# A fused RWKV and mixture-of-experts kernel: pair four's first norm beside the first routing, VectorE's weight differences moved, POOL released behind `h_lo`, its second statistics on ScalarE

## The chip, the cores and the metric

One core of one Trainium2 chip. The time is device microseconds (us) of one execution, median of several; lower is better. The engines are TensorE (PE in the profile), VectorE (DVE), ScalarE (ACT), GpSimd (POOL) and SyncE (SP), which issues most DMAs. Each works through its own instructions in order, and they meet at semaphores.

## What is computed

The input `x` has 16 sequences of 128 tokens with 256 channels. Two layers follow each other:

```python
x = x + tanh(g_xattn) * wkv(time_decay, time_first, layernorm(x), ctx)   # k = layernorm(x), v = ctx
x = x + tanh(g_ffn) * moe(layernorm(x))
```

`wkv` is a decaying sum along time: per channel and step, `y = (a + e^(u+k) v) / (b + e^(u+k))`, with running sums `a` and `b` that decay by `e^w` and take in `e^k v` and `e^k`. `moe` has 32 experts of 96 hidden units each; a softmax over `x @ gate_weight.T` picks 8 experts per token, weights under 0.05 are dropped, and the result is the sum over experts of `c_e * (silu(x Wg) * (x Wu)) Wd`.

## The kernel before

**Tiling.** Two sequences form a pair (256 tokens); eight pairs, numbered one to eight in this text and p = 0 to 7 in the code. Four sequences form a group of 512 tokens, g = 0 to 3. The experts' hidden units are cut across experts into 24 slices `j` of 128 rows (four of each expert). A unit `n = 24 g + j` is one slice for one group; `down(n)` adds its product to `ps_acc`. Of the first eight units the projections are made per pair: projection `d` (0 to 7) covers two units and one pair, from 8 on `d` is the unit.

**Precision.** Weights, normalised tokens and hidden values are split into an f16 high and low part, so a product takes three matmuls (`project`, L880 to L886; `down`, L950). `w_hi` is made by ScalarE (`weight_high`), `w_lo` by POOL for nine slices (`POOL_LOWS`), by TensorE and ScalarE for 2 to 4 (`PE_LOWS`), and by VectorE (`dve_weight_low`) for the others. The f32 weights pass through a ring of four (`w_stage`); the load of slice j waits for `w_lo` of slice j - 4.

**What a pair needs.** Statistics of `x` (`dve_stats1` on VectorE, or `act_sums1` and `act_squares1` on ScalarE), POOL's power for the reciprocal deviation (`pool_scale1`), the norm on ScalarE (`act_norm1`), transposes to keys (`pe_keys`), their exponential (`act_exp`), products with the context (`dve_values`), two scans, sums, two reciprocals (`dve_inverse`), the mix and the residual (`dve_residual`) on VectorE. Then TensorE transposes the result back (`pe_natural`), second statistics (`dve_stats2` or `act_stats2`), `pool_scale2`, `act_norm2`, `pe_normalised`, `act_x_high` and `dve_x_low`. A group's logits (`pe_logits`) go through `dve_route_logits`, `act_route_exp`, `dve_route_weights`, `dve_route_spread`, `pe_comb` and `act_comb` to the weights `comb`, by which `dve_h` multiplies the hidden values. `act_high` and `dve_low` split these into `h_hi` and `h_lo`.

**Order.** It is written out by hand. After a start without a loop, every engine runs a loop over m from -8 to 95. In step m TensorE makes the projections of unit m + 6 and `down(m)`; VectorE the product of projection m + 6 (`dve_prod`, L671), `dve_low(m + 1)` (L519), perhaps one `dve_weight_low` (L664) and a piece of a pair's work, and `dve_h(m + 3)` (L678). `pair_at(m, two, even, odd)` returns the pair whose piece falls on this step. For pair four, p = 3, the start is base -6: keys and exponential at m = 2, values at 3, scans at 6 and 7, sums at 8, reciprocals at 9 and 10, residual at 11, natural form at 13. Pair three's first scan comes before the loop's units (m = -6), the rest from m = 2 on, its reciprocals at 3 and 4. POOL subtracts slices 11, 12, 18 and 19 beside those four reciprocals; the semaphore `sums_ready`, raised in `dve_inverse` (L611), lets it.

ScalarE's functions Exp and Silu lie in different tables; a change of function between them costs a table load. Pair four's keys go to the bank `ps_h`, which logits, `comb`'s transposes and natural forms use as well.

## Time and profile before

| | us |
|---|---|
| median of 3 runs | 424.73 (424.48 to 424.78) |
| the profiled execution's own time | 424.68 |
| its span | 422.9 |
| TensorE busy | 407.5 |
| VectorE busy | 305.7 |
| ScalarE busy | 211.8 |
| POOL busy | 38.9 |

The span is the time from the first to the last instruction in the profile. Rows of a timeline give start and duration in us, the engine and line of the code, the operation, the tile written and those read, and in brackets the engine's idle time before and the instruction that ended it. Durations of successive operations overlap a little, so the distance from start to start is what an operation takes of its engine's time. TensorE's matmuls are pipelined and their ends are modelled.

### The profile page before, as it was taken

To read this page: it belongs to the slowest core of one execution; us is meant where nothing else is said; L and a number is where in the kernel's file an instruction comes from. 1 tells how busy PE (TensorE), PEld (TensorE's weight loads), DVE (VectorE), ACT (ScalarE), POOL (GpSimd) and SP (SyncE) were. 2 spreads that over 40 slices of the span, in tenths; PEclk is the share of its full clock that TensorE was granted. 3 is DMA by queue.
4 is the path that set the end of the run, shared out by engine and by line. 5 is a ranking of instruction groups with operands and counts; after the bars stand their busy time and mean duration, and the time that the engine had idled before them with its cause. 6 is when DMAs were issued, how large, how long until landed. Compare 5 with 4: busy or idle time off the path is not lost.

```text
span 422.9 us, 5786 instructions
## 1 busy us (share of the span) xinstructions
PE 407.5 (96%) x2126; PEld 203.9 (48%) x2126; DVE 305.7 (72%) x544; ACT 211.8 (50%) x404; POOL 38.9 (9%) x59
## 2 busy tenths in 40 slices
PE   7799898999999999999999999999999999999996
PEld 5488643443445444444454444444444444444442
DVE  5997969999858897588556897688657554544555
ACT  5888694666577355434558345343254233233232
POOL 3352203122200000101100000100100000000000
PEclk9999999999999999999999999999999999999999
DMA  7937022236000010000000010000000010000001
GB/s 239 336 117 243 5 74 74 76 105 231 2 2 0 0 52 0 0 2 1 2 0 2 1 50 2 0 2 0 0 2 0 2 50 2 0 1 2 0 1 51
DMA packets 11453, 18.24 MB, mean 43 GB/s; under 512 B 1184, under 2 KB 7328, under 8 KB 11424
## 3 DMA queue, kind: packets, MB, share of 16 engines
q1 hardware_dynamic: 11136, 17.83, 12.6%
q8 instruction: 17, 0.28, 0.3%
q14 instruction: 12, 0.10, 0.1%
q10 hardware_dynamic: 288, 0.04, 0.1%
HBM read 15.77 MB, written 2.10 MB: 42 GB/s over the span
## 4 chain that ended last, share of the span: by engine, by line
PE 77%; DVE 15%; ACT 4%; issue 3%; POOL 1%; DMA 1%; DVEq 0%; ACTq 0%
PE ps_acc L961 25%; PE ps_up L884 24%; PE ps_gate L884 24%; DVE G L612 3%; DVE h_lo L519 2%; DVE G L601 2%; DVE hidden L671 2%; DVE G L606 1%; DVE w_lo L664 1%; DMA x_nat<-in_x 1%; PE ps_h L813 1%; PE ps_h L836 1%; ACT L397 1%; PE ps_h L846 1%; POOL rs L496 1%
## 5 line engine op out<-in xcount | busy, mean ns | idle before, releaser
L397 ACT ACTIVATE hidden<-ps_gate 128x512 f32<-128x512 f32 x96 | 57.3, 596 | 179.4 <-PE ps_gate L884 179.1
L671 DVE TENSOR_TENSOR hidden<-hidden,ps_up 128x512 f32<-128x512 f32 x96 | 65.7, 686 | 99.5 <-PE ps_up L884 84.7
L961 PE MATMUL ps_acc<-h_hi,w_hi 128*128 128x512 f16 x192 | 72.8, 379 | 4.3 <-DVE h_lo L519 4.1
L884 PE MATMUL ps_gate<-xn_hi,w_hi 128*128 128x512 f16 (+1 forms) x204 | 74.3, 364 | 0.9 <-POOL w_lo L514 0.9
L884 PE MATMUL ps_up<-xn_hi,w_hi 128*128 128x512 f16 (+1 forms) x204 | 74.3, 364 | 0.0
L884 PE MATMUL ps_up<-xn_lo,w_hi 128*128 128x512 f16 (+1 forms) x204 | 74.3, 364 | 0.0
L884 PE MATMUL ps_up<-xn_hi,w_lo 128*128 128x512 f16 (+1 forms) x204 | 74.3, 364 | 0.0
L884 PE MATMUL ps_gate<-xn_hi,w_lo 128*128 128x512 f16 (+1 forms) x204 | 74.3, 364 | 0.0
L884 PE MATMUL ps_gate<-xn_lo,w_hi 128*128 128x512 f16 (+1 forms) x204 | 74.3, 364 | 0.0
L961 PE MATMUL ps_acc<-h_lo,w_hi 128*128 128x512 f16 x192 | 72.8, 379 | 0.0
L961 PE MATMUL ps_acc<-h_hi,w_lo 128*128 128x512 f16 x192 | 72.8, 379 | 0.0
L519 DVE TENSOR_TENSOR h_lo<-hidden,h_hi 128x512 f16<-128x512 f32 x96 | 68.3, 712 | 0.6 <-ACT h_hi L404 0.5
L678 DVE TENSOR_TENSOR hidden<-hidden,comb 128x512 f32<-128x512 f32 x96 | 65.9, 687 | 1.2
L404 ACT CAST h_hi<-hidden 128x512 f16<-128x512 f32 x96 | 58.5, 610 | 5.0 <-DVE hidden L678 5.0
L961 PEld LDWEIGHTS ps_acc<-h_hi,w_hi 128*128 128x128 f16 x192 | 18.8, 98 | 29.6 <-DVE h_lo L519 8.0
L884 PEld LDWEIGHTS ps_up<-xn_lo,w_hi 128*128 128x128 f16 x204 | 20.0, 98 | 21.1
L884 PEld LDWEIGHTS ps_up<-xn_hi,w_lo 128*128 128x128 f16 x204 | 20.0, 98 | 21.1
L884 PEld LDWEIGHTS ps_gate<-xn_hi,w_lo 128*128 128x128 f16 x204 | 20.0, 98 | 21.1
L884 PEld LDWEIGHTS ps_up<-xn_hi,w_hi 128*128 128x128 f16 x204 | 20.0, 98 | 21.0
L961 PEld LDWEIGHTS ps_acc<-h_hi,w_lo 128*128 128x128 f16 x192 | 18.8, 98 | 22.7
L884 PEld LDWEIGHTS ps_gate<-xn_hi,w_hi 128*128 128x128 f16 x204 | 19.9, 98 | 19.7 <-POOL w_lo L514 1.4
L961 PEld LDWEIGHTS ps_acc<-h_lo,w_hi 128*128 128x128 f16 x192 | 18.8, 98 | 21.6
(151 smaller groups left out, 391.6 us busy)
## 6 DMA issues: line engine op xcount, KB each, us to landing
w_stage<-in_weights SPq DMA_DIRECT2D x24, 384.0 KB, 3.1
x_nat<-in_x SPq DMA_DIRECT2D x8, 256.0 KB, 3.9
ctxT<-in_ctx SPq DMA_DIRECT2D x8, 256.0 KB, 4.9
xT<-in_xt SPq DMA_DIRECT2D x8, 256.0 KB, 5.5
out_y<-xT SPq DMA_DIRECT2D x8, 256.0 KB, 2.0
gate_w<-in_gate ACTq DMA_DIRECT2D x1, 32.0 KB, 2.8
par<-in_params ACTq DMA_DIRECT2D x1, 4.0 KB, 2.4
```

What stands on the lines that cost most here:

```text
L397: nc.scalar.activation(hidden_of(d), bank_of(ps_gate[:, d % 2, :], d), ACT.Silu, scale=GU_UNSCALE).then_inc(silu_ready, 1)
L404: nc.scalar.copy(h_hi[:, n % SRING, :], hidden[:, n % HRING, :]).then_inc(hh_ready, 1)
L496: ch.link(nc.gpsimd.tensor_tensor(rs[:, p], ve[:, p], halfpow[:].unsqueeze(2), ALU.pow))
L519: nc.vector.tensor_tensor(h_lo[:, n % SRING, :], hidden[:, n % HRING, :], h_hi[:, n % SRING, :], ALU.subtract).then_inc(hl_ready, 1)
L601: ch.link(nc.vector.tensor_tensor_scan(flat(G[:, kh]), flat(lam[:, kh]), flat(F[:, p % 2, kh]), 0.0, ALU.mult, ALU.add))
L606: ch.link(nc.vector.scalar_tensor_tensor(now, now, c_in[:, kh:kh + 1], F[:, p % 2, kh, :, 1:], ALU.mult, ALU.add))
L612: ch.link(nc.vector.reciprocal(den, den))
L664: nc.vector.scalar_tensor_tensor(w_lo[:, j, :], w_stage[:, j % WRING, :], WSCALE, w_hi[:, j, :], ALU.mult, ALU.subtract).then_inc(wl_dve, 1)
L671: nc.vector.tensor_tensor(h, h, bank_of(ps_up[:, d % 3, :], d), ALU.mult).then_inc(prod_ready, 1)
L678: nc.vector.tensor_tensor(h, h, comb[:, n // NJ % 2, :], ALU.mult).then_inc(h_ready, 1)
L884: last = nc.tensor.matmul(acc, w[:, n % NJ, col], xx[:, kh, tok], start=(kh == 0 and i == 0), stop=(kh == KH - 1 and i == 2))
L961: last = nc.tensor.matmul(ps_acc[:, m, :], w[:, j, col], h[:, n % SRING, :], start=(j == 0 and i == 0), stop=(j == NJ - 1 and i == 2), ski ...
```

## The change

- Pair four's statistics move from ScalarE to VectorE, behind `dve_prod(2)`; POOL's `pool_scale1(3)` comes ahead of the loop; on ScalarE `act_norm1(3)` stands ahead of the first routing's Exp, behind an activation that loads the table, and `act_exp(3)` behind `act_exp(2)`; on TensorE `pe_keys(3)` behind `first_low(4)`, into a bank of `ps_acc`.
- `w_hi` of slices 9 and 10 and `w_lo` of 8, 9 and 10 are made earlier. Pair three's two scans move to m = 0 and 1. `dve_low(1)` comes ahead of `dve_prod(7)`.
- `dve_inverse` in the loop waits for `h_lo` of the step before it raises `sums_ready`.
- Pair four's second statistics go from VectorE (m = 13) to two passes on ScalarE (`act_stats2`, m = 13).
- The norms raise a semaphore per sequence, and the transposes of keys wait per sequence. Pair one's second norm comes ahead of `act_weight_low(4)`, its transposes go to another bank, and the shift for it is made inside pair three's statistics.

Indentation is cut by eight columns; lines of context are left out.

```diff
--- before.py
+++ after.py
...
@@ -137,7 +137,7 @@
 def keys_at(p):
-    return {0: ps_up[:, 0, :], 1: ps_acc[:, 0, :], 2: ps_acc[:, 1, :]}.get(p, ps_h[:])
+    return {0: ps_up[:, 0, :], 1: ps_acc[:, 0, :], 2: ps_acc[:, 1, :], 3: ps_acc[:, 0, :]}.get(p, ps_h[:])
...
@@ -147,6 +147,9 @@
     return ps_up[:, 1, :] if p == 0 else ps_h[:]
+def normed_at(p):
+    return ps_up[:, 0, :] if p == 0 else tail_at(p)
...
@@ -241,7 +244,7 @@
     for j in range(OPEN, NJ):
-        if j not in POOL_LOWS and j > OPEN and m == (j - 9 if j < 11 else j - 8):
+        if j not in POOL_LOWS and j > OPEN + 2 and m == (j - 9 if j < 11 else j - 8):
             return j
...
@@ -255,7 +258,7 @@
     if p >= XRING:
-        sp.wait_ge(xn1_ready, p - XRING + 1)
+        sp.wait_ge(xn1_ready, PAIR * (p - XRING + 1))
     sp.dma_start(x_nat[:, p % XRING, :, :],
...
@@ -349,9 +352,8 @@
     for i in range(PAIR):
-        last = nc.scalar.activation(xn1[:, p % 2, i, :], x_nat[:, p % XRING, i, :], ACT.Identity,
-                                    bias=nm1[:, p, i, :], scale=rs1[:, p, i, :])
-    last.then_inc(xn1_ready, 1)
+        nc.scalar.activation(xn1[:, p % 2, i, :], x_nat[:, p % XRING, i, :], ACT.Identity,
+                             bias=nm1[:, p, i, :], scale=rs1[:, p, i, :]).then_inc(xn1_ready, 1)
...
@@ -368,13 +370,13 @@
     for i in range(PAIR):
-        last = nc.scalar.activation(xn2[:, p % 2, i, :], nat[:, i, :], ACT.Identity,
-                                    bias=nm2[:, p, i, :], scale=rs2[:, p, i, :])
-    last.then_inc(xn2_ready, 1)
+        nc.scalar.activation(xn2[:, p % 2, i, :], nat[:, i, :], ACT.Identity,
+                             bias=nm2[:, p, i, :], scale=rs2[:, p, i, :]).then_inc(xn2_ready, 1)
...
     act.wait_ge(xnT_ready, p + 1)
-    nc.scalar.copy(xn_hi[:, :, tokens(p)], tail_at(p).rearrange("p (k t) -> p k t", k=KH)).then_inc(xh_ready, 1)
+    nc.scalar.copy(xn_hi[:, :, tokens(p)],
+                   normed_at(p).rearrange("p (k t) -> p k t", k=KH)).then_inc(xh_ready, 1)
...
@@ -436,8 +438,8 @@
     weight_high(act, 5)
+    act_norm2(act, 0)
     act_weight_low(act, 4)
-    act_norm2(act, 0)
     act_x_high(act, 0)
...
@@ -445,38 +447,40 @@
     act_norm1(act, 2)
-    act_sums1(act, ch, 3)
     act_silu(act, 2)
     weight_high(act, 8)
+    weight_high(act, 9)
     act_norm2(act, 1)
...
     act_x_high(act, 1)
+    nc.scalar.activation(table_warm[:], halfpow[:, 0:1], ACT.Exp)
+    act_norm1(act, 3)
     act_route_exp(act, 0)
     act_exp(act, 2)
+    act_exp(act, 3)
     for m in range(-OPEN, NU):
...
             act_route_exp(act, g)
-        if (p := pair_at(m, None, 1, 8)) is not None:
+        if (p := pair_at(m, None, 1, 8)) is not None and p > 3:
             act_exp(act, p)
         if m == -6:
-            weight_high(act, 9)
+            weight_high(act, 10)
         if (g := routed_at(m, 3)) is not None:
...
             act_ctx(act, 2)
-            act_squares1(ch, 3)
         if m == -4:
             act_comb(act, 0)
-            act_norm1(act, 3)
         if (n := cast_at(m)) is not None:
...
             act_x_high(act, p)
-        if (p := pair_at(m, 13, 10, None)) is not None:
+        if (p := pair_at(m, 13, 10, 19)) is not None and (p == 3 or p % 2 == 0):
             act_stats2(act, ch, p)
...
@@ -485,7 +489,7 @@
             act_norm1(act, p)
-        if OPEN + 2 <= m + 10 < NJ:
+        if OPEN + 3 <= m + 10 < NJ:
             weight_high(act, m + 10)
...
@@ -497,11 +501,11 @@
 def pool_scale1(pool, ch, p):
-    pool_rsqrt(pool, ch, p, ve1, rs1, less1, nm1, var1_ready, nm1_ready, dev1 if p > 2 else None)
+    pool_rsqrt(pool, ch, p, ve1, rs1, less1, nm1, var1_ready, nm1_ready, dev1 if p > 3 else None)
...
     pool_rsqrt(pool, ch, p, ve2, rs2, less2, nm2, var2_ready, nm2_ready,
-               dev2 if p > 1 and p % 2 == 0 else None,
+               dev2 if p == 3 or p > 1 and p % 2 == 0 else None,
                1.0 / (XSCALE * XSCALE))
...
@@ -545,9 +549,8 @@
     pool_scale2(pool, ch, 1)
+    pool_scale1(pool, ch, 3)
     for m in range(-OPEN, NU):
-        if m == -6:
-            pool_scale1(pool, ch, 3)
         if (p := pair_at(m, None, -7, -5)) is not None and p > 3:
...
@@ -571,6 +574,8 @@
     stats(ch, x_nat[:, p % XRING], st1, mv1, p)
+    if p == 2:
+        dve_first_shift2(dve)
     nc.vector.tensor_scalar(less1[:, p], mv1[:, p, :, 0:1], -1.0, None, ALU.mult)
...
@@ -606,8 +611,11 @@
-def dve_inverse(dve, ch, kh):
+def dve_inverse(dve, ch, kh, behind=None):
     den = G[:, kh, 0:PAIR, 0:T]
+    if behind is not None:
+        dve.wait_ge(hl_ready, behind + 1)
     nc.vector.sem_inc(sums_ready, 1)
...
@@ -720,7 +728,6 @@
     dve_stats1(dve, ch, 2)
-    dve_first_shift2(dve)
     dve_scan(dve, ch, 1, 0)
...
@@ -736,8 +743,10 @@
     dve_prod(dve, 2)
+    dve_stats1(dve, ch, 3)
+    dve_weight_low(dve, 8)
     dve_x_low(dve, 1)
-    dve_weight_low(dve, 8)
+    dve_weight_low(dve, 9)
     dve_route_logits(dve, ch, 0)
...
@@ -750,10 +759,12 @@
             dve_h(dve, 1)
+        if m in (-3, -2):
+            dve_low(dve, m + 3)
         if (d := projected_at(m)) is not None:
             dve_prod(dve, d)
-        if m in (-3, -2):
-            dve_low(dve, m + 3)
+        if m == -6:
+            dve_weight_low(dve, 10)
         if 3 <= m + 1 < NU:
...
@@ -768,21 +779,21 @@
             dve_values(dve, ch, p)
-        if (p := pair_at(m, 0, 3, 12)) is not None:
+        if (p := pair_at(m, 6, 3, 12)) is not None:
             dve_scan(dve, ch, p, 0)
-        if (p := pair_at(m, 8, 4, 13)) is not None:
+        if (p := pair_at(m, 7, 4, 13)) is not None:
             dve_scan(dve, ch, p, 1)
...
         if (p := pair_at(m, 9, 6, 15)) is not None:
-            dve_inverse(dve, ch, 0)
+            dve_inverse(dve, ch, 0, m + 1)
         if (p := pair_at(m, 10, 7, 16)) is not None:
-            dve_inverse(dve, ch, 1)
+            dve_inverse(dve, ch, 1, m + 1)
         if (p := pair_at(m, 11, 8, 17)) is not None:
...
             dve_residual(dve, p)
-        if (p := pair_at(m, None, None, 19)) is not None:
+        if (p := pair_at(m, None, None, 19)) is not None and p > 3:
             dve_stats2(dve, ch, p)
...
@@ -790,13 +801,13 @@
 def pe_keys(pe, p):
-    pe.wait_ge(xn1_ready, p + 1)
-    if p >= 3:
+    if p > 3:
         pe.wait_ge(below_ready, p // 2)
...
     for i in range(PAIR):
+        pe.wait_ge(xn1_ready, PAIR * p + i + 1)
         for kh in range(KH):
...
@@ -813,24 +824,30 @@
-def pe_first_x_diff(pe):
-    pe.wait_ge(xn2_ready, 1)
-    diff = ps_up[:, 2, :]
+def pe_first_normalised(pe):
+    xnT, diff = by_half(normed_at(0)), by_half(ps_up[:, 2, :])
     for i in range(PAIR):
+        pe.wait_ge(xn2_ready, i + 1)
         for kh in range(KH):
-            nc.tensor.matmul(diff[:, kh * PTOK + i * T:kh * PTOK + (i + 1) * T],
-                             xn2[:, 0, i, kh * P:(kh + 1) * P], ident[:], start=(i == 0 and kh == 0), stop=False,
-                             skip_group_check=True)
+            last = nc.tensor.transpose(xnT[:, kh, i, :], xn2[:, 0, i, kh * P:(kh + 1) * P], ident[:])
+        if i == PAIR - 1:
+            last.then_inc(xnT_ready, 1)
+        for kh in range(KH):
+            nc.tensor.matmul(diff[:, kh, i, :], xn2[:, 0, i, kh * P:(kh + 1) * P], ident[:],
+                             start=(i == 0 and kh == 0), stop=False, skip_group_check=True)
     pe.wait_ge(xh_ready, 1)
     for kh in range(KH):
-        last = nc.tensor.matmul(diff[:, kh * PTOK:(kh + 1) * PTOK], minus[:], xn_hi[:, kh, tokens(0)],
+        last = nc.tensor.matmul(ps_up[:, 2, kh * PTOK:(kh + 1) * PTOK], minus[:], xn_hi[:, kh, tokens(0)],
                                 start=False, stop=(kh == KH - 1), skip_group_check=True)
...
+def by_half(bank):
+    return bank.rearrange("p (k s t) -> p k s t", k=KH, t=T)
 def pe_normalised(pe, p):
-    pe.wait_ge(xn2_ready, p + 1)
-    xnT = tail_at(p).rearrange("p (k s t) -> p k s t", k=KH, t=T)
+    pe.wait_ge(xn2_ready, PAIR * (p + 1))
+    xnT = by_half(tail_at(p))
     for i in range(PAIR):
...
@@ -952,8 +969,8 @@
     for m in range(KH):
-        if n == 0 and m == 1:
-            pe.wait_ge(F_ready, KH * 3)
+        if n == 0 and m == 0:
+            pe.wait_ge(F_ready, KH * 4)
         if j == 0 and g:
...
@@ -978,9 +995,8 @@
     pe_warm(pe, 12)
-    pe_normalised(pe, 0)
+    pe_first_normalised(pe)
     pe.wait_ge(wl_act, len(PE_LOWS))
-    pe_first_x_diff(pe)
     first_high(pe, 0)
...
@@ -997,11 +1013,12 @@
     first_low(pe, 4)
+    pe_keys(pe, 3)
     for m in range(-OPEN, NU):
...
             pe_logits(pe, PAIR * g + 1)
-        if (p := pair_at(m, None, 1, 8)) is not None:
+        if (p := pair_at(m, None, 1, 8)) is not None and p > 3:
             pe_keys(pe, p)
...
             pe_comb(pe, g)

```

## Rows read from the trace of the kernel before

**Rows 1.** Busy time by stretch: stretch, length, engines' busy time (instructions), clock, DMA.

```profile
60.00:98.00 38.00, 34.07 (x158) 15.04 (x157) 37.20 (x45) 24.57 (x52) 9.73 (x7) 1.00 0.25 84
```

**Rows 2.** Timeline of TensorE: start us, duration us, line, operation, idle before, releaser.

```profile
41.03 0.27 PE L884 MATMUL ps_gate<-xn_hi,w_hi 128*128 128x256 f16 x1
...
50.96 0.39 PE L961 MATMUL ps_acc<-h_hi,w_hi 128*128 128x512 f16 x1 [1.47 <-DVE h_lo L519]
...
53.56 0.60 PE L801 MATMUL ps_h<-ident,xn 128*128 128x128 f32 x4
53.99 0.38 PE L884 MATMUL ps_gate<-xn_hi,w_hi 128*128 128x512 f16 x1
...
61.62 0.39 PE L961 MATMUL ps_acc<-h_hi,w_hi 128*128 128x512 f16 x1 [0.99 <-DVE h_lo L519]
...
68.64 0.39 PE L884 MATMUL ps_gate<-xn_hi,w_hi 128*128 128x512 f16 x1 [0.91 <-POOL w_lo L514]
...
97.43 0.39 PE L961 MATMUL ps_acc<-h_hi,w_hi 128*128 128x512 f16 x1 [0.88 <-DVE h_lo L519]
...
103.43 0.38 PE L884 MATMUL ps_gate<-xn_hi,w_hi 128*128 128x512 f16 x1
```

**Rows 3.** The chain that ended last, in order of time: start us, us.

```profile
106.19 1.29 PE ps_acc L961 x6
```

**Rows 4.** Timeline of ScalarE, 0 to 83 us.

```profile
8.13 0.84 ACT L362 ACTIVATE F<-ps_up,u_low 128x256 f32<-128x256 f32 x2 [0.20 <-PE ps_up L801]
...
40.13 0.31 ACT L385 ACTIVATE E<-lg 128x128 f32<-128x128 f32 x1 [1.11 <-DVE lg L634]
...
41.18 1.28 ACT L397 ACT_TABLE_LOAD   x1
...
48.58 1.09 ACT L352 ACTIVATE xn<-x_nat,nm,rs 128x256 f32<-128x256 f32 x2 [1.49 <-POOL nm L497]
...
58.35 1.28 ACT L397 ACT_TABLE_LOAD   x1
...
80.32 0.39 ACT L323 ACTIVATE unread<-ps_h 128x256 f16<-128x256 f32 x1
...
82.57 0.84 ACT L305 ACTIVATE w_hi<-w_stage 128x768 f16<-128x768 f32 x1
```

**Rows 5.** Timeline of VectorE, 37 to 103 us.

```profile
37.75 0.69 DVE L625 TENSOR_TENSOR xn_lo<-ps_h,xn_hi 128x512 f16<-128x512 f32 x1 [2.34 <-ACT xn_hi L377]
...
50.21 0.69 DVE L519 TENSOR_TENSOR h_lo<-hidden,h_hi 128x512 f16<-128x512 f32 x1 [0.52 <-ACT h_hi L404]
...
52.62 0.95 DVE L664 SCALAR_TENSOR_TENSOR w_lo<-w_stage,w_hi 128x768 f16<-128x768 f32 x1
...
60.27 0.69 DVE L671 TENSOR_TENSOR hidden<-hidden,ps_up 128x512 f32<-128x512 f32 x1 [3.97 <-ACT hidden L397]
...
61.48 1.23 DVE L601 TENSOR_TENSOR_SCAN G<-lam,F 128x516 f32<-128x516 f32 x1
...
66.12 0.69 DVE L593 TENSOR_TENSOR F<-F,ctxT 128x512 f32<-128x512 f32 x1
66.95 1.75 DVE L612 RECIPROCAL G<-G 128x256 f32<-128x256 f32 x1
...
69.95 1.53 DVE L519 TENSOR_TENSOR h_lo<-hidden,h_hi 128x512 f16<-128x512 f32 x1
...
95.83 1.54 DVE L519 TENSOR_TENSOR h_lo<-hidden,h_hi 128x512 f16<-128x512 f32 x1
...
102.19 0.69 DVE L621 TENSOR_TENSOR xT<-G,xT 128x512 f32<-128x512 f32 x1
```

**Rows 6.** Timeline of POOL, 46 to 71 us.

```profile
46.63 1.63 POOL L496 TENSOR_TENSOR rs<-ve,halfpow 128x2 f32<-128x2 f32 x1
...
66.94 1.64 POOL L514 TENSOR_TENSOR w_lo<-w_stage,w_hi 128x768 f16<-128x768 f32 x1 [18.40 <-DVEq L611]
68.99 1.95 POOL L514 TENSOR_TENSOR w_lo<-w_stage,w_hi 128x768 f16<-128x768 f32 x1 [0.41 <-DVEq L611]
```

## The prediction, made before the changed kernel was run

> **What bounds the kernel now.** I began with busy time by stretch, then the matmul engine's timeline, then the other three engines' timelines for the same microseconds. TensorE is the engine whose work sets the end: after 97.43 its rows follow one another without a wait, six 512-column matmuls every 1.29 us [rows 3], up to the last product. Nothing that this change does to another engine after that point can gain time; it can only lose some. Ahead of it the picture is other. Between 60 and 98 us TensorE is busy for 34.07 of 38 us, and VectorE for 37.20 [rows 1]: there VectorE sets the pace. TensorE's own rows name it: `down(3)` begins at 61.62 after waiting for `h_lo`, `gate(11)` at 68.64 after waiting for the POOL part of `w_lo`, `down(11)` at 97.43 for `h_lo` again, and before all that `down(0)` at 50.96 [rows 2]. So the question is how much of TensorE's waiting from 50 to 103 us goes, and whether VectorE can keep up.
>
> How much there is follows from starts. From `down(0)` at 50.96 to `gate(19)` at 103.43 are 52.47 us [rows 2]. In them lie 13 down products and 11 gate and 11 up projections, 35 groups of six at 1.295 us = 45.3 us [rows 3], and four sets of transposes (pair four's keys, pair three's natural form and normalised form, pair four's natural form), each 0.43 us from start to start as the pair 53.56 and 53.99 shows [rows 2], 1.7 us. That is 47.1 us of work, so 5.4 us are waits.
>
> **The change part by part.**
>
> *Pair four's keys and exponential.* Now ScalarE loads the table of Exp for it and behind it that of Silu, two loads of 1.28 us, the second at 58.35 [rows 4]; VectorE stands still for 3.97 us until 60.27 behind the Silu that waits for this [rows 5], and that is what opens TensorE's wait at 61.62. The change puts this exponential right behind pair three's, where the table of Exp is already in. Two loads go, 2.6 us. The load that `table_warm` brings is the one that the first routing's Exp caused anyway, merely ahead of `act_norm1(3)`.
> The Trainium skill (ScalarE: Activation LUTs, "What ACT_TABLE_LOAD costs") gives a switch about 2.66 us with its drain; two would be 5.3 us. The trace speaks for the smaller price: the Silu behind the load at 58.35 was over in time for the product at 60.27 [rows 4, 5]. The sum goes by the wait of 3.97 us, not by either.
>
> *What it costs at its new place.* The keys' transposes (0.43 us) stand behind `first_low(4)`, where `gate(5)` now begins at 41.03 [rows 2], and `act_exp(3)` waits for them. ScalarE reaches the old table load at 41.18; now it waits until about 41.7, computes some 0.9 us and loads the table then, so `act_silu(4)` comes some 1.3 us later, near 43.8. TensorE, 0.43 us later itself, will wait about 0.4 us for it before `gate(6)`. Against it: the squares of pair four leave ScalarE (about 1.1 us, half of the 2.25 us that one pair's second statistics take from 80.32 to 82.57), and so does `act_norm1(3)` at 48.58, which waited 1.49 us for POOL and took 1.09 [rows 4]. The latter stood in front of the cast for which `dve_low(0)` waited 0.52 us at 50.21 [rows 5]. Following the queues through (silu 4, weights 10, silu 5, context, silu 6, comb; on VectorE product 5 about 45.7, weights 10, values, `h` 0 and 1, product 6, `low` 0 about 49.7) puts `down(0)` at 50.5 instead of 50.96: 0.5 us earlier (bounds 0 and 0.9), and with pair four's 0.43 us already done.
>
> *The first norm itself.* `act_norm1(3)` now stands ahead of `act_route_exp(0)`, which begins at 40.13 after a wait of 1.11 us [rows 4]. The load begins at about 37.7 as before, the warm-up and two activations of 1.1 us end about 40.1: it just fits. It needs POOL's power of pair four. That took 1.63 us at 46.63 beside a busy VectorE [rows 6]. VectorE's statistics of it fall into the wait of 2.34 us before `dve_x_low(1)` [rows 5], end about 36.6, so POOL is done between 38.4 and 39.3; at the late end the routing moves by 0.2 us. I take nothing, range 0 to 0.3.
>
> *Weight differences moved.* `dve_weight_low` of 9 and 10, 0.95 us each [rows 5], leave the loop's start for places where VectorE waits: 9 behind `dve_x_low(1)`, where the logits are not yet there, 10 in the shade of product 5. Beyond them only the wait for the cast of `h` 2, which weights 9 covered so far, opens: up to 0.8 us on VectorE, while TensorE is on `down(0)` and `down(1)`. Stages 12 to 14 are loaded earlier; SP's loads for pairs five and six stand in the same place.
>
> *POOL held.* Today the semaphore for POOL is raised as soon as VectorE's queue reaches it, long before the reciprocal runs. POOL's subtraction at 68.99 therefore met `h_lo` at 69.95, which took 1.53 us instead of 0.68; three such rows, the last at 95.83 [rows 5]. They end 0.5 us after POOL does: 68.99 + 1.95 = 70.94, and 69.95 + 1.53 = 71.48 [rows 5, 6]. An operation with two operands in SBUF waits until POOL is through. At 66.94 and 66.95, where POOL and reciprocal begin together, neither is longer than usual (1.64 and 1.75) [rows 5, 6]. So 3 x 0.85 = 2.5 us go from VectorE. The new wait for `hl_ready` has behind it the reciprocal and all the rest of VectorE's queue; a queue that must drain costs 0.03 to 0.2 us (values at 66.12 to reciprocal at 66.95 is 0.83 us for a duration of 0.69), three or four times, 0.5 us.
> The Trainium skill (SBUF — State Buffer, the shared port pair) calls this an exclusive lock held for the whole instruction, the first to start having it. By that rule the third hold is risky, since `dve_weight_low(17)` now runs while POOL is released; see the rivals.
>
> *Is VectorE then fast enough?* It ends `dve_residual(3)` at 102.88 now [rows 5]. It loses 3.97 us of waiting, 1.9 of weights and 2.5 of stretches, 8.4; it gets pair three's scan of 1.23 us [rows 5], which now lies inside the loop, 0.8 for the cast and 0.5 of drains, 2.5. Net 5.9 less, begun 0.5 us earlier: 6.4 earlier, about 96.5. TensorE, without a wait from 50.5, needs 47.1 - 0.4 = 46.7 us and is at `gate(19)` at 97.2, its transposes of pair four due at 96.7. The two meet within 0.2 us there, and also at pair three's transposes (VectorE done 72.4, TensorE there 72.5). So of 5.4 us of waits nearly all go, and any loss on VectorE will be seen one for one.
>
> *The start.* The keys' transposes of pair one begin after half the norm; the exponential at 8.13 waited 0.20 us for them [rows 4]. VectorE follows without slack to the residual of pair two, so 0.2 us comes through (0 to 0.2). The second norm of pair one ahead of `act_weight_low(4)`, by halves and with the shift earlier, brings the first projections forward by some 0.5 us; but TensorE then waits for pair two's residual in front of `pe_natural(1)`, so that is worth nothing.
>
> *Second statistics of pair four on ScalarE.* 2.25 us [rows 4] go onto ScalarE in the step where it also has pair six's first statistics, 6.4 us of work in a step of 3.9. VectorE's product 20 waits for it about 2 us, but its own statistics are gone there; `low(15)` still comes 0.8 us before `down(15)`. Nothing, range 0 to 1.
>
> **Sum.** 0.2 at the start + 0.5 at `down(0)` + 0.4 of keys already done + 5.2 (5.4 less about 0.2 of waits that stay) = 6.3 us. As the two engines are level and no row shows how the waits mesh, I leave 0.3 for that: 6.0. The profiled execution took 424.68 us for a span of 422.9, so its span should come to about 416.9; the median before is 424.73, which gives **418.7 us**. A change of 0.2% (0.85 us) is about what can be told from none.
>
> **The rivals.**
> *The hold misses at the third place, or elsewhere VectorE is late.* If POOL takes its reads before `dve_weight_low(17)`, that waits for 1.64 us; VectorE, level with TensorE, passes it on: 420.4. If the stretched `h_lo` all stayed, so that the hold doesn't do what it says, 2.5 us and the drains come back: 421.7. For it: VectorE has no slack. Against it: the difference is started before the semaphore is raised, and a running operation has made POOL wait instead (1.95 for 1.64 [rows 6]).
> *ScalarE becomes the bound near 100 us*, the 6.4 us above with waits between them: 419.7. Against it 0.8 us of cover.
> *Slower.* `pe_keys(3)` now stands in TensorE's queue ahead of `gate(5)`, and it hangs on POOL's power, then on the norm, which stands ahead of the routing's Exp. If VectorE's two-operand operations shut POOL out until the end of the first routing, some 4.5 us behind the Exp at 40.13, keys come at 46 instead of 41 and routing with them, a circle of some 5 us for `down(0)`, and VectorE's work for the loop starts that much later: 5.4 + 3 lost against 6.0, 427. It decides against the change once POOL's result is later than 39.2 + 6.0 = 45.2. The row at 46.63 speaks against it: beside just as busy a VectorE the power took 1.63 us.
>
> **How the numbers follow.** Forecast 70% (its own range 418.1 to 419.6), the hold or VectorE late 15% (to 421.7), ScalarE the bound 5%, slower 4%; the rest, 6%, a small part of the gain for a reason I don't see, most of it under 424. The range 418.0 to 420.8 leaves the worst of the VectorE cases and the slower one out, some 15 to 20%. Faster 0.94, same 0.02, slower 0.04.
>
> **What would show it.** Right: no table load between 44 and 110 us; `h_lo` nowhere near 1.5 us; TensorE without a wait over 0.3 us after `down(0)`; that at about 50.3; POOL's subtractions beginning with the reciprocals; `gate(19)` near 97. A wait before `pe_natural(1)` and one of 0.4 before `gate(6)`. Wrong: `dve_weight_low(17)` at 2.5 us, TensorE waiting for `h_lo` between 90 and 98, or a wait behind `act_silu(20)`.

## The result, and the profile after

| | before | after |
|---|---|---|
| median of the runs compared, us | 424.75 (424.48 to 425.21, 4 runs) | 417.69 (417.51 to 417.85, 4 runs) |
| span of the profiled execution, us | 422.9 | 415.9 |
| ratio after to before | | 0.9833, 95% interval 0.9816 to 0.985 |

The changed kernel takes 7.06 us less. The prediction said 6.0 less and ended its range at 418.0, 0.3 us above the measured time. The direction and the steps inside the loop came as told; the term for the start did not, and with it the size. Most of what follows asks where the other microsecond is.

The page of the changed kernel: busy time by engine, shares of the chain that ended last, and the one group of gate products and the one group of down products that waited at all.

```profile
PE 405.5 (98%) x2126; PEld 203.6 (49%) x2126; DVE 303.3 (73%) x544; ACT 209.2 (50%) x403; POOL 37.4 (9%) x59
...
PE 91%; DVE 6%; ACT 1%; DMA 1%; issue 0%; POOL 0%; DVEq 0%
...
L901 PE MATMUL ps_gate<-xn_hi,w_hi 128*128 128x512 f16 (+1 forms) x204 | 74.3, 364 | 0.3 <-ACT hidden L399 0.3
...
L978 PE MATMUL ps_acc<-h_hi,w_hi 128*128 128x512 f16 x192 | 72.8, 379 | 0.2 <-DVE h_lo L523 0.2
```

The same stretch as in [rows 1], busy time of TensorE, its weight loads, VectorE, ScalarE and POOL, then clock and DMA:

```profile
60.00:98.00 38.00, 38.00 (x184) 17.94 (x183) 37.19 (x50) 23.58 (x51) 10.69 (x10) 1.00 0.39 127
```

TensorE is busy for all 38 us (34.07 before). VectorE is as busy as it was, 37.19 against 37.20: in the same 38 us it now does more of the pairs' work (50 instructions against 45), because none of that time is spent standing behind POOL. The two engines are level, as the prediction had it.

TensorE's timeline after: transposes of pair two's natural form, of pair four's keys, `gate(6)`, `down(0)`, pair four's natural form, `gate(19)`.

```profile
31.45 0.66 PE L824 MATMUL ps_h<-ident,xT 128*128 128x128 f32 x4
...
40.42 0.60 PE L812 MATMUL ps_acc<-ident,xn 128*128 128x128 f32 x4
...
43.95 0.27 PE L901 MATMUL ps_gate<-xn_hi,w_hi 128*128 128x256 f16 x1 [0.31 <-ACT hidden L399]
...
49.80 0.39 PE L978 MATMUL ps_acc<-h_hi,w_hi 128*128 128x512 f16 x1
...
96.01 0.60 PE L824 MATMUL ps_h<-ident,xT 128*128 128x128 f32 x4
96.44 0.38 PE L901 MATMUL ps_gate<-xn_hi,w_hi 128*128 128x512 f16 x1
```

`gate(19)` begins at 96.44 instead of 103.43 [rows 2], 6.99 us earlier, which is the whole difference of the spans (7.0). It splits by starts:

- **Up to pair two's natural form**: 32.07 before (row below), 31.45 after: 0.62 us. Predicted 0.2.
- **From there to `down(0)`**: 18.89 us before (50.96 - 32.07), 18.35 after: 0.54. Predicted 0.5.
- **From `down(0)` to `gate(19)`**: 52.47 before, 46.64 after: 5.83, of which 0.43 are the keys' transposes, now ahead of `down(0)`, and 5.4 the waits. Predicted 0.4 and 5.2, less 0.3 kept back for the way in which the engines mesh.

ScalarE's timeline after, around the first routing: table of Exp, first norm of pair four, the routing's Exp, `act_exp(2)`, `act_exp(3)`, table of Silu, `act_silu(4)`.

```profile
37.12 1.28 ACT L457 ACT_TABLE_LOAD   x1
...
38.52 1.08 ACT L355 ACTIVATE xn<-x_nat,nm,rs 128x256 f32<-128x256 f32 x2
39.51 0.31 ACT L387 ACTIVATE E<-lg 128x128 f32<-128x128 f32 x1
39.73 0.82 ACT L364 ACTIVATE F<-ps_acc,u_low 128x256 f32<-128x256 f32 x2
41.05 0.84 ACT L364 ACTIVATE F<-ps_acc,u_low 128x256 f32<-128x256 f32 x2 [0.51 <-PE ps_acc L812]
41.91 1.28 ACT L399 ACT_TABLE_LOAD   x1
43.21 0.60 ACT L399 ACTIVATE hidden<-ps_gate 128x512 f32<-128x512 f32 x1
```

The routing's Exp has no idle time before it: the norm fits. The exponential waits 0.51 us for its keys. Between 44 and 110 us no table load is left. The Trainium skill (ScalarE: Activation LUTs, "What ACT_TABLE_LOAD costs") adds a drain of about 1.38 us to a load of about 1.28; here the load is 1.28 us, the exponential ahead ends at 41.89, right before it, and the Silu starts 1.30 us after the load's start (41.91 to 43.21); so this trace shows the load and no drain beside it.

POOL's timeline after: pair four's power, then the four held subtractions.

```profile
36.08 1.33 POOL L500 TENSOR_TENSOR rs<-ve,halfpow 128x2 f32<-128x2 f32 x1 [1.57 <-DVE ve L580]
...
62.00 1.65 POOL L518 TENSOR_TENSOR w_lo<-w_stage,w_hi 128x768 f16<-128x768 f32 x1 [24.31 <-DVEq L619]
65.82 1.64 POOL L518 TENSOR_TENSOR w_lo<-w_stage,w_hi 128x768 f16<-128x768 f32 x1 [2.18 <-DVEq L619]
...
85.76 2.23 POOL L518 TENSOR_TENSOR w_lo<-w_stage,w_hi 128x768 f16<-128x768 f32 x1 [6.32 <-DVEq L619]
90.22 1.65 POOL L518 TENSOR_TENSOR w_lo<-w_stage,w_hi 128x768 f16<-128x768 f32 x1 [2.22 <-DVEq L619]
```

VectorE's timeline after: the residual of pair two, the only `h_lo` with a wait, the reciprocals at 62.01 and 65.83, `dve_weight_low(17)` with the reciprocal behind it, the residual of pair four, product 20.

```profile
30.71 0.69 DVE L629 TENSOR_TENSOR xT<-G,xT 128x512 f32<-128x512 f32 x1
...
52.23 0.69 DVE L523 TENSOR_TENSOR h_lo<-hidden,h_hi 128x512 f16<-128x512 f32 x1 [0.68 <-ACT h_hi L406]
...
62.01 1.75 DVE L620 RECIPROCAL G<-G 128x256 f32<-128x256 f32 x1 [0.17 <-DVE F L598]
...
65.00 0.68 DVE L523 TENSOR_TENSOR h_lo<-hidden,h_hi 128x512 f16<-128x512 f32 x1
65.83 1.75 DVE L620 RECIPROCAL G<-G 128x256 f32<-128x256 f32 x1
...
85.54 0.95 DVE L672 SCALAR_TENSOR_TENSOR w_lo<-w_stage,w_hi 128x768 f16<-128x768 f32 x1
86.41 1.75 DVE L620 RECIPROCAL G<-G 128x256 f32<-128x256 f32 x1
...
95.14 0.69 DVE L629 TENSOR_TENSOR xT<-G,xT 128x512 f32<-128x512 f32 x1
...
104.94 0.69 DVE L679 TENSOR_TENSOR hidden<-hidden,ps_up 128x512 f32<-128x512 f32 x1 [2.87 <-ACT hidden L399]
```

POOL's subtractions and the reciprocals now begin together (62.00 and 62.01, 65.82 and 65.83), and no `h_lo` takes 1.5 us. At the third place it is POOL that pays: 2.23 us instead of 1.65, behind a difference that VectorE had begun 0.22 us earlier. The rival in which VectorE waits there did not occur. The residual of pair four ends at 95.83, 0.18 us before TensorE wants it at 96.01: level, but on the right side. Before the change it ended at 102.88 (102.19 + 0.69) [rows 5], so it is 7.05 us earlier; 1.16 of that are the earlier start of the loop (0.62 + 0.54), and the 5.89 left are the 5.9 net that the prediction had added up for VectorE.

### The profile page after: what moved, and what is told of

Read it like the earlier page. It is cut to its first block, busy times and chain, and to the rows that moved or that the text cites. A ratio compares the mean times of both kernels' runs of the same rounds, so it can differ in the third digit from the quotient of the medians.

```text
span 415.9 us, 5784 instructions
## 1 busy us (share of the span) xinstructions
PE 405.5 (98%) x2126; PEld 203.6 (49%) x2126; DVE 303.3 (73%) x544; ACT 209.2 (50%) x403; POOL 37.4 (9%) x59
## 4 chain that ended last, share of the span: by engine, by line
PE 91%; DVE 6%; ACT 1%; DMA 1%; issue 0%; POOL 0%; DVEq 0%
PE ps_acc L978 30%; PE ps_up L901 29%; PE ps_gate L901 29%; DVE G L620 2%; DVE G L606 1%; PE ps_h L824 1%; DMA x_nat<-in_x 1%; PE ps_h L853 1%; DVE G L611 1%; PE ps_h L863 1%; DVE st L568 1%; PE ps_h L873 0%; PE ps_h L812 0%; DVE G L624 0%; DVE xT L629 0%
## 5 line engine op out<-in xcount | busy, mean ns | idle before, releaser
L523 DVE TENSOR_TENSOR h_lo<-hidden,h_hi 128x512 f16<-128x512 f32 x96 | 65.6, 684 | 0.8 <-ACT h_hi L406 0.7
L620 DVE RECIPROCAL G<-G 128x256 f32<-128x256 f32 x16 | 28.1, 1754 | 2.2 <-DVE F L598 0.2
```

The source lines that it names most:

```text
L523: nc.vector.tensor_tensor(h_lo[:, n % SRING, :], hidden[:, n % HRING, :], h_hi[:, n % SRING, :], ALU.subtract).then_inc(hl_ready, 1)
L620: ch.link(nc.vector.reciprocal(den, den))
```

## The experiments

Each kernel ran beside runs of the kernel before, whose medians lay between 424.72 and 424.87 us. A difference to the changed kernel, which ran in another session, is therefore only good to about 0.15 us.

### The hold taken out of the changed kernel

```diff
-                dve_inverse(dve, ch, 0, m + 1)
+                dve_inverse(dve, ch, 0)
...
-                dve_inverse(dve, ch, 1, m + 1)
+                dve_inverse(dve, ch, 1)
```

> The changed kernel, but the reciprocals in the loop no longer wait for h_lo before POOL is released. Theory (VectorE has no slack between 60 and 96 us, so its losses pass to TensorE one for one): h_lo at 1.5 us returns at three places, 2.5 us on VectorE less 0.5 us of waits that go, TensorE waits for h_lo or the residual about 1.8 us in all, time about 419.5 us (1.8 above the changed kernel). Rival (TensorE alone sets the pace now, the stretches are hidden by its queue): under 0.5 us above the changed kernel.

Measured: 419.72 us, ratio 0.9877, 2.0 us above the changed kernel. VectorE's timeline of this kernel, an `h_lo` that meets POOL with the reciprocal behind it, and a later pair of the same two without POOL:

```profile
65.01 1.53 DVE L523 TENSOR_TENSOR h_lo<-hidden,h_hi 128x512 f16<-128x512 f32 x1
66.47 1.74 DVE L620 RECIPROCAL G<-G 128x256 f32<-128x256 f32 x1
...
147.40 0.68 DVE L523 TENSOR_TENSOR h_lo<-hidden,h_hi 128x512 f16<-128x512 f32 x1
148.00 1.75 DVE L620 RECIPROCAL G<-G 128x256 f32<-128x256 f32 x1
```

POOL's timeline of it, the subtraction that it meets:

```profile
64.05 1.95 POOL L518 TENSOR_TENSOR w_lo<-w_stage,w_hi 128x768 f16<-128x768 f32 x1 [0.39 <-DVEq L619]
```

TensorE's timeline of it, the two waits after 60 us:

```profile
72.39 0.66 PE L824 MATMUL ps_h<-ident,xT 128*128 128x128 f32 x4 [0.37 <-DVE xT L629]
92.47 0.39 PE L978 MATMUL ps_acc<-h_hi,w_hi 128*128 128x512 f16 x1 [0.86 <-DVE h_lo L523]
```

The three stretched operations are back (65.01, 85.57 and 90.88), 2.5 us on VectorE. What the hold itself costs comes off that: with it the reciprocal begins 0.83 us after its `h_lo` (65.00 to 65.83), without it 0.60 (147.40 to 148.00), so 0.23 us at 65.83 and as much at 90.23. For the reciprocal at 62.01, which follows the values, it costs 0.03 (61.15 to 62.01 with it, 61.19 to 62.02 without), and at 86.41 nothing: 0.5 us in all, as the prediction had put it. The 2.0 us left are what TensorE sees, 1.6 of them at the two rows above, by the starts of TensorE in both kernels, which say more than the brackets. VectorE has next to no slack: the step of the prediction that made it level with TensorE holds.

### The hold alone, in the kernel before

```diff
-        def dve_inverse(dve, ch, kh):
+        def dve_inverse(dve, ch, kh, behind=None):
             den = G[:, kh, 0:PAIR, 0:T]
+            if behind is not None:
+                dve.wait_ge(hl_ready, behind + 1)
...
-                dve_inverse(dve, ch, 0)
+                dve_inverse(dve, ch, 0, m + 1)
...
-                dve_inverse(dve, ch, 1)
+                dve_inverse(dve, ch, 1, m + 1)
```

> The kernel before with only the wait for h_lo ahead of the reciprocals of the loop. Theory (one VectorE with no slack): none of the three h_lo over 0.7 us, VectorE 2 us earlier by the last of them, TensorE's waits at 71.5, 77.3, 97.4 and 101.6 (2.2 us from start to start) nearly gone, 422.9 us. Rival (another wait takes their place, so the hold pays only with the other edits): 424 us or more.

Measured: 422.69 us, ratio 0.9948 (0.9933 to 0.9963), 2.1 us less than before. TensorE's waits of this kernel after 45 us, all of them:

```profile
50.94 0.39 PE L963 MATMUL ps_acc<-h_hi,w_hi 128*128 128x512 f16 x1 [1.47 <-DVE h_lo L519]
61.61 0.39 PE L963 MATMUL ps_acc<-h_hi,w_hi 128*128 128x512 f16 x1 [1.00 <-DVE h_lo L519]
66.26 0.39 PE L963 MATMUL ps_acc<-h_hi,w_hi 128*128 128x512 f16 x1 [0.59 <-DVE h_lo L519]
68.67 0.39 PE L886 MATMUL ps_gate<-xn_hi,w_hi 128*128 128x512 f16 x1 [0.94 <-POOL w_lo L514]
```

The hold removes what comes after the first reciprocals, among it the wait at 97.43 [rows 2], and leaves all that has its cause earlier. It is worth the same 2.0 to 2.1 us with and without the rest, so here it adds up with the other parts.

### Pair four's keys and exponential back in the loop

```diff
             act_exp(act, 2)
-            act_exp(act, 3)
...
-                if (p := pair_at(m, None, 1, 8)) is not None and p > 3:
+                if (p := pair_at(m, None, 1, 8)) is not None:
                     act_exp(act, p)
...
             first_low(pe, 4)
-            pe_keys(pe, 3)
...
-                if (p := pair_at(m, None, 1, 8)) is not None and p > 3:
+                if (p := pair_at(m, None, 1, 8)) is not None:
                     pe_keys(pe, p)
```

The bank, the waits of `pe_keys` and the wait of `down(0)` go back with them. The first norm stays beside the routing. 

> The changed kernel, but pair four's keys and exponential stand at m = 2 again, in the bank ps_h; its norm stays ahead of the first routing. Theory (what counts is by how much the product of unit 8 comes later on VectorE): ScalarE loads two tables behind the weights of slice 11, Silu of unit 8 at about 57.3, product at 58.0 instead of 56.6, so 1.4 us late, less 0.3 to 0.5 us that the routing gains: about 418.7 us. Rival (the whole wait of 3.97 us of the kernel before comes back): about 421 us.

Measured: 419.14 us, ratio 0.9864, 1.45 us above the changed kernel. VectorE's timeline of this kernel, product 8:

```profile
57.77 0.69 DVE L678 TENSOR_TENSOR hidden<-hidden,ps_up 128x512 f32<-128x512 f32 x1 [1.73 <-ACT hidden L399]
```

TensorE's timeline of it, a wait for POOL's part of `w_lo`:

```profile
64.90 0.39 PE L900 MATMUL ps_gate<-xn_hi,w_hi 128*128 128x512 f16 x1 [0.43 <-POOL w_lo L517]
```

Two table loads return (53.69 and 55.85) and open a wait of 1.73 us on VectorE, not of 3.97 as in the kernel before [rows 5], the rest of the change having moved both queues; which part of it shortens this wait was not tried. In exchange `down(0)` comes 0.6 us earlier, at 49.19, without the keys ahead of it, though it then waits 0.46 us for `h_lo`. Of the changed kernel's 7.06 us this move carries about 1.4.

### The weights of slices 9 and 10 back in the loop

```diff
             weight_high(act, 8)
-            weight_high(act, 9)
...
             dve_x_low(dve, 1)
-            dve_weight_low(dve, 9)
...
-                if m == -6:
-                    dve_weight_low(dve, 10)
```

(with the conditions of `weight_high` and of the list of slices as before). 

> The changed kernel, but the high and low parts of slices 9 and 10 are made where they were (low parts at m = 0 and 1). VectorE gets 1.75 us in the loop, less 0.7 us of waiting for the cast of h 2 and up to 0.6 us that it starts sooner. Theory: 0.3 to 0.6 us later at pair four's natural form, 418.1 us. Rival (nothing covers it): 419.4 us. Rival (VectorE has slack after all): 417.7 us.

Measured: 418.79 us, ratio 0.9859 (0.9846 to 0.9872), 1.1 us above the changed kernel, between the two expectations. VectorE then stands idle where the change had put the differences: 1.04 us before the routing's maximum at 38.93 (0.17 in the changed kernel), 0.38 before 46.80 and 0.42 before the `h_lo` at 49.71. It pays for the 1.9 us of differences later, and TensorE waits 0.43 us at 64.73 for POOL. So filling idle VectorE time at the start with work of the loop is a gain in its own right, of somewhat over half the work moved. ScalarE's `w_hi` of the two slices moved with it, and what that alone is worth was not tried.

### Second statistics of pair four back on VectorE

```diff
-                if (p := pair_at(m, 13, 10, 19)) is not None and (p == 3 or p % 2 == 0):
+                if (p := pair_at(m, 13, 10, None)) is not None:
...
-                if (p := pair_at(m, None, None, 19)) is not None and p > 3:
+                if (p := pair_at(m, None, None, 19)) is not None:
                     dve_stats2(dve, ch, p)
```

(and POOL's source of them.) 

> The changed kernel with pair four's second statistics on VectorE at m = 13. Theory: this part of the change is worth nothing, 417.7 us within 0.2; VectorE's wait of 2.87 us for Silu 20 shrinks, TensorE has no wait either way. Rival (ScalarE's crowded step costs something in the changed kernel): 417.2 us. Rival (VectorE can't carry them): 418.5 us or more.

Measured: 417.74 us against 417.69: nothing. With them on ScalarE product 20 waits 2.87 us for a Silu. With them on VectorE that wait is gone, and the next products wait 1.12 us at 107.10 and 1.56 us at 111.42, both for TensorE; TensorE has no wait in that stretch in either kernel and sets the pace there. This part of the change neither helps nor hurts.

### The start: all of it undone, all of it alone

Undone, in the changed kernel:

```diff
-            act_norm2(act, 0)
             act_weight_low(act, 4)
+            act_norm2(act, 0)
...
-            if p == 2:
-                dve_first_shift2(dve)
...
             dve_stats1(dve, ch, 2)
+            dve_first_shift2(dve)
...
+            pe.wait_ge(xn1_ready, PAIR * (p + 1))
...
-                pe.wait_ge(xn1_ready, PAIR * p + i + 1)
...
-            pe_first_normalised(pe)
+            pe_normalised(pe, 0)
             pe.wait_ge(wl_act, len(PE_LOWS))
+            pe_first_x_diff(pe)
```

> The changed kernel with all edits of the first 25 us undone (semaphores per sequence in use at the keys, the second norm of pair one behind the weights of slice 4, the shift behind pair three's statistics). It tells where the 0.41 us between pair two's two reciprocals went (0.56 us idle before, 0.15 after). If it hangs on the start edits, it is back, pair two's natural form starts at 32.1 and the time is 0.6 us above the changed kernel, 418.3. If it hangs on where the instructions lie in VectorE's stream or on chance, the gap stays at 0.15, natural form at 31.65, and the time is 0.2 above, 417.9.

Alone, in the kernel before (the same lines the other way round):

```diff
-            act_weight_low(act, 4)
             act_norm2(act, 0)
+            act_weight_low(act, 4)
...
+            if p == 2:
+                dve_first_shift2(dve)
...
-            pe_normalised(pe, 0)
+            pe_first_normalised(pe)
             pe.wait_ge(wl_act, len(PE_LOWS))
-            pe_first_x_diff(pe)
```

> The kernel before with only the edits of the first 25 us. If the gap between pair two's reciprocals hangs on these edits: gap 0.15, natural form of pair two at 31.45, everything behind it 0.6 us earlier, 424.1 us. If not: gap 0.56, 31.87, 424.5 us. In neither case does the earlier first projection (about 0.7 us) reach the end.

Measured: undone 418.31 us (ratio 0.9844), 0.62 us above the changed kernel; alone 424.07 us (0.9976, 0.9964 to 0.9988), 0.8 us below the runs of before beside it (424.87). Against the runs of before beside each, the start is worth 0.5 us with the rest of the change and 0.8 us alone; the trace of before against that of after shows 0.62. All three are well over the 0.2 of the prediction. Where it lies shows on VectorE, on the way to pair two's residual. VectorE's timeline of the kernel before, a row that the prediction had not read:

```profile
28.81 1.75 DVE L612 RECIPROCAL G<-G 128x256 f32<-128x256 f32 x1 [0.56 <-DVE G L612]
```

TensorE's timeline of the kernel before, the transposes of pair two's natural form:

```profile
32.07 0.66 PE L813 MATMUL ps_h<-ident,xT 128*128 128x128 f32 x4
```

VectorE's timeline of the changed kernel, the same reciprocal:

```profile
28.19 1.76 DVE L620 RECIPROCAL G<-G 128x256 f32<-128x256 f32 x1 [0.15 <-DVE G L620]
```

And of the changed kernel with the start undone:

```profile
28.60 1.76 DVE L618 RECIPROCAL G<-G 128x256 f32<-128x256 f32 x1 [0.55 <-DVE G L618]
```

Between the two halves of one reciprocal, with nothing to wait for but each other, VectorE idled for 0.56 us, and after the change for 0.15. The residual comes 0.61 us earlier (31.32 to 30.71): 0.41 by this gap, and 0.20 because the reciprocal ahead already begins earlier (26.49 to 26.29). The prediction gave these 0.2 us to the halves of the first norm. One pair of traces can't show that, as with the start undone this reciprocal begins at 26.30 too; over five kernels without the halves it begins at 26.30 to 26.54, over nine with them at 26.03 to 26.36, and the means, 26.42 and 26.22, are 0.2 us apart.

### The start taken apart

Only the shift moved into pair three's statistics, in the kernel before:

```diff
+            if p == 2:
+                dve_first_shift2(dve)
...
             dve_stats1(dve, ch, 2)
-            dve_first_shift2(dve)
```

> The kernel before with only pair one's shift moved into pair three's statistics, which needs one waiting instruction more on VectorE. If the place in the stream decides: gap 0.15, 424.45 us. If it is the semaphores per sequence: gap 0.56, 424.85.

Only the halves of the first norm, in the kernel before:

```diff
-            pe.wait_ge(xn1_ready, p + 1)
...
             for i in range(PAIR):
+                pe.wait_ge(xn1_ready, PAIR * p + i + 1)
```

> The kernel before with only the first norms' semaphore per sequence and the keys waiting per sequence; VectorE's stream keeps its length. Place in the stream: gap stays 0.56, exponential of pair one at 7.93 instead of 8.13, all of VectorE 0.2 us earlier, 424.65 us. If this edit removes the gap: 424.25.

Measured: 424.91 us (1.0003, 0.9994 to 1.0013) and 424.56 us (0.9997, 0.9988 to 1.0007). The shift's place makes the gap 0.15 us and no time is won; with the halves alone the gap stays 0.55, and nothing that can be measured is won either.

One small instruction more in VectorE's stream, well ahead of the reciprocals, in the kernel before (it clears a tile that is written over later):

```diff
             nc.vector.tensor_scalar(tgd[:], tg[:, 1:2], 1.0 / WSCALE, None, ALU.mult)
+            nc.vector.memset(q[:], 0.0)
```

> The kernel before with one VectorE instruction more and nothing else: a fill of the small tile q near 7.5 us, where VectorE then waits anyway (q is written again before it is read). In all profiles so far pair two's second reciprocal stood idle for 0.56 us where it is the 65th instruction of VectorE's stream, and for 0.15 where it is the 66th. If the place in the stream decides, the idle time is 0.15 and the residual of pair two ends 0.4 us earlier; TensorE, which gets there only at 31.9, gives on no more than 0.17 of it, 424.6 us. If something of the start edits itself decides: 0.56, and 424.8 us.

Measured: 424.77 us (1.0001, 0.9992 to 1.001). The gap is down from 0.56 us to 0.15; in VectorE's timeline of this kernel the two reciprocals are one row (3.65 us for two of 1.75):

```profile
26.45 3.65 DVE L612 RECIPROCAL G<-G 128x256 f32<-128x256 f32 x2
...
30.86 0.69 DVE L621 TENSOR_TENSOR xT<-G,xT 128x512 f32<-128x512 f32 x1
```

So what the shift does is not the matter, only that something stands ahead. Counted by the records of the trace, semaphore instructions included, the second reciprocal waits 0.55 to 0.56 us where it is the 64th of VectorE (before, start undone, halves alone, hold alone) and 0.15 where it is the 65th (the ten others); the expectations number them one higher.

But the residual at 30.86, 0.46 us earlier than 31.32, is not used: TensorE's transposes begin at 32.24, since TensorE is late itself. TensorE's timeline of this kernel, the second-norm transposes of pair one:

```profile
24.09 0.66 PE L837 MATMUL ps_up<-ident,xn 128*128 128x128 f32 x4 [1.25 <-ACT xn L371]
```

ScalarE's timeline of this kernel, `weight_high(5)`, some operations ahead of that norm:

```profile
20.79 0.84 ACT L305 ACTIVATE w_hi<-w_stage 128x768 f16<-128x768 f32 x1 [1.19 <-DMA w_stage<-in_weights]
```

And of the kernel before:

```profile
20.39 0.84 ACT L305 ACTIVATE w_hi<-w_stage 128x768 f16<-128x768 f32 x1 [0.75 <-DMA w_stage<-in_weights]
```

ScalarE stands behind the load of slice 5's weights, and that landed 0.4 us later in this execution, with nothing in the edit that touches it. From the second-norm transposes of pair one TensorE needs 8.15 us to pair two's natural form where nothing holds it (24.09 to 32.24). In the kernel before they begin at 23.69, so TensorE was ready at 31.84 and waited 0.23 us for the residual. That is all that VectorE alone can give there, and a late load takes it away.

The last run on the start asks for TensorE's side: the changed kernel with only pair one's second norm back behind `act_weight_low(4)`, gap and halves kept.

```diff
-            act_norm2(act, 0)
             act_weight_low(act, 4)
+            act_norm2(act, 0)
...
-            pe_first_normalised(pe)
+            pe_normalised(pe, 0)
             pe.wait_ge(wl_act, len(PE_LOWS))
+            pe_first_x_diff(pe)
```

> The changed kernel, but pair one's second norm stands behind the weights of slice 4 again and its transposes go as before; the semaphores per sequence for the keys and the shift's place stay, so VectorE is as early as in the changed kernel. Theory (both are needed: VectorE's residual of pair two ends at 31.4, and TensorE must be there): TensorE comes 0.4 to 0.5 us after the residual, natural form of pair two at 31.85 instead of 31.45, 418.1 us. What the prediction said (the earlier first projections are worth nothing): 417.7 us.

Measured: 418.08 us (417.8 to 418.33), 0.4 us above the changed kernel. TensorE's timeline of this kernel, the second-norm transposes of pair one and the natural form of pair two:

```profile
23.75 0.65 PE L850 MATMUL ps_up<-ident,xn 128*128 128x128 f32 x4 [1.25 <-ACT xn L373]
...
31.90 0.60 PE L824 MATMUL ps_h<-ident,xT 128*128 128x128 f32 x4
```

VectorE's timeline of it, the residual of pair two:

```profile
30.74 0.69 DVE L629 TENSOR_TENSOR xT<-G,xT 128x512 f32<-128x512 f32 x1
```

VectorE's residual is where it is in the changed kernel (30.74 against 30.71), and ScalarE got the weights of slice 5 at the same time in both (20.45); TensorE's transposes are 0.45 us late (31.90 against 31.45). The two sides must both be early, and the change makes them so. VectorE's side alone gives 0.2 us or less; TensorE's side alone was not run, but as TensorE waited 0.23 us for the residual before the change, that trace leaves nothing for it.

### A version that goes further

The changed kernel with pair four's keys inside the last part of `first_low(4)`, between the gate and the up projections of slice 1, so that `act_exp(3)` finds them ready:

```diff
             project(1, tokens_of(d), 0, gates[:, PTOK:]).then_inc(gate_done, 1)
+            if d == DOUBLES:
+                pe_keys(pe, 3)
...
             first_low(pe, 4)
-            pe_keys(pe, 3)
```

> The changed kernel with pair four's keys 0.65 us earlier on TensorE, between the gate and the up projection of slice 1 in first_low(4). ScalarE then needn't wait 0.51 us between the two exponentials. Theory: Silu 4 and the whole routing tail come 0.4 to 0.5 us earlier, no wait ahead of gate(6), down(0) at 49.4 instead of 49.8, 417.3 us. Rival (down(0) hangs on VectorE's queue, or the time is made up elsewhere): 417.7 us, as the changed kernel.

Measured: 417.25 us (417.03 to 417.33), ratio 0.9823 (0.981 to 0.9837), the lowest of all. In ScalarE's timeline of this kernel the exponentials of pairs three and four are one row, with the table behind them:

```profile
39.51 1.55 ACT L364 ACTIVATE F<-ps_acc,u_low 128x256 f32<-128x256 f32 x4
41.08 1.28 ACT L399 ACT_TABLE_LOAD   x1
```

The table comes 0.83 us earlier, TensorE's wait of 0.31 us before `gate(6)` is gone, and pair four's natural form begins at 95.32 instead of 96.01. Of these 0.69 us, 0.22 are not the edit's: already pair two's natural form, far ahead of it, begins at 31.23 in this trace instead of 31.45. The 0.47 left agree with the median, 0.44 us lower. It confirms the cost that the prediction had put on the keys' new place (0.4), by taking it away.

## Why the prediction was right or wrong

**What held.** TensorE's waits between 50 and 103 us go (5.4 us of 5.4; 5.2 predicted), since VectorE's work is brought level with it. `down(0)` gains 0.54 us beyond the start (0.5 predicted), at the price of 0.5 us before `act_exp(3)` and a gap ahead of `gate(6)`, seen as 0.31 us in brackets and 0.47 from start to start (0.4 predicted). The keys' 0.43 us lie ahead of it. The first norm fits before the routing's Exp. The hold turns 3 x 0.85 us on VectorE into nothing and costs 0.5 us there, by both the run that removes it and the run that has it alone: 2.0 to 2.1 us net. The second statistics cost nothing; their wait on product 20 is 2.87 us for 2 predicted.

**The rivals.** The third hold was the likeliest of them. There a VectorE instruction with two operands in SBUF and a POOL one met within 0.22 us, and the one begun first kept going: 0.95 us for the difference, 2.23 for POOL. The Trainium skill (SBUF — State Buffer, "SBUF: two separate sides") has this as a lock, taken for a whole instruction by the first; this trace agrees, and so does the `h_lo` of 1.53 us in the run without the hold: POOL ends 1.50 us after VectorE's difference, `h_lo` 0.54 us after POOL's subtraction, each its usual 1.65 and 0.68 less about 0.15. The slow rival needed POOL's power of pair four later than 45.2; it ended at 37.41, earlier also than the 38.4 to 39.3 expected, so the margin was over 7 us. ScalarE near 100 us did not become the bound.

**Wrong: the start.** Two sentences failed.
The first is that "VectorE follows without slack to the residual of pair two, so 0.2 us comes through (0 to 0.2)". It was not without slack: 0.41 us more idle time than now stood in the row of the reciprocal at 28.81, with nothing of the data to explain it, and the change happens to remove it by adding one instruction ahead. The measured term is 0.62 by the traces.
The second is that the second norm of pair one ahead of `act_weight_low(4)` "is worth nothing", since TensorE waits for pair two's residual anyway. That was read off the trace of before with the residual in its old place, and TensorE waited there for only 0.23 us. Once VectorE is 0.6 us earlier, TensorE would be the late one, and the second norm is worth 0.4 us, as the run with it alone undone shows. The prediction looked at one wait and not at what lies right behind it. Without either of the two the start would have given about 0.2 us, so the second term is part of the 0.62 and not beside it. That the gap went is luck: nobody had aimed at it.
The start accounts for 0.42 of the 1.0 us between forecast and result. The other parts are 0.3 us that were kept back for waits between two level engines, 0.23 for waits and keys in the loop that were all gone, and 0.04 at `down(0)`: 0.99 together. Nothing in the trace of before stood for the 0.3. The range went down from the forecast only by 0.7 and up by 2.1. With every wait of the loop gone and the gap at the start counted, the prediction's own terms come to 0.6 + 0.5 + 0.4 + 5.4 = 6.9 us, thus 417.8, within 0.15 us of the measured time.

**Open.** Why the reciprocal stands idle for 0.4 us more in one place of VectorE's stream than in the next is not shown. A small transfer of instructions (8 KB on queue 14) lies near these microseconds in every kernel, at 27.1 to 27.9 us where the gap is missing and at 30.5 to 30.7 us where it is there. As it begins 1.9 us or more after the late reciprocal has started, the gap can't have waited for its end; whether the two have a common cause no run shows.

## What to carry to other kernels

When two engines are level, take the bound of the gain from the case where all waits of the late one go, and let the range reach it and a little beyond; a reserve for unseen waits belongs into the upper end, not into the forecast. When a part is costed at nothing because another wait hides it, ask whether the same change shortens that wait. And read every idle time on the path whose releaser is the instruction just before on the same engine and which is longer than its neighbours': here it was no dependency of the data, and one instruction far ahead removed it. When two traces are compared, look first at a point ahead of the edit: here such points differ by up to 0.4 us from one execution to the next, with the landing of a load.

## What the hardware showed that was not expected

- A position in the stream costs time: the same reciprocal waits 0.55 to 0.56 us as the 64th record of VectorE and 0.15 us as the 65th, over 14 kernels (before, after and the twelve above). One cleared tile in front was enough to remove it, and alone was worth nothing (1.0001).
- The semaphore that releases POOL is raised by VectorE's queue far ahead of its place in time: without the hold POOL began at 64.05 what belongs to a reciprocal at 66.47. A wait for VectorE's own last `h_lo` in front of it costs 0.23 us (65.00 to 65.83 against 147.40 to 148.00) and puts both at one moment.
